# A selective scan with its softplus sum on TensorE, five of eight state pairs multiplied by ScalarE, and deeper rings

## What was changed

The softplus of z is relu(z) plus log(1 + exp(-|z|)), with a correction for what rounding loses in the sum 1 + e. Before, GpSimd made it in three passes of 128x1536 (`make_low`, `make_log`, `make_delta`) and a fourth one made delta x u. Now GpSimd keeps two (`make_low` with the sign turned, `make_du`); TensorE sums `lnx`, `low` and `rl` in `ps_x` by three matmuls with the identity for each of three 512-column parts, and ScalarE drains the sums with the bias that was a pass of its own. Five of eight pairs take B by ScalarE's `outer`, three by VectorE. The steps come in another order: three steps of an `outer` pair, then two of a VectorE pair. The ring of `h` and that of `hc` have six tiles in place of four, and the sum into `ps_y` lags by five steps in place of four. The columns of `h` that the next chunk starts from are copied by ScalarE, each second step, in the place of GpSimd. Small tiles now share one buffer, `yfwd` shares `ysb`, and loads are ordered anew.

```diff
-HRING = 4
+HRING = 6
+CRING = 6
 ARING = 4
-YLAG = 4
+YLAG = 5
+SP_PAIRS = 5
+MUL_PAIRS = NS // QN - SP_PAIRS
...
-            k = i // QSTEPS
-            return k, 2 * k + i % 2, (i % QSTEPS) // 2
+            p, r = divmod(i, DG + 2)
+            if r < DG:
+                return p, r
+            m = 2 * p + r - DG
+            return SP_PAIRS + m // DG, m % DG
...
+                def step_sum(W, k):
+
+                    part = slice(k * MM, (k + 1) * MM)
+                    if k == 0:
+                        pe.wait_ge(soft_act, W * 4 + 4)
+                        wait_alone(pe, prep_step, W * 2 + 1, mark)
+                    pe.matmul(ps_x[:, :], ident[:, :], lnx[:, part], start=True, stop=False)
+                    pe.matmul(ps_x[:, :], ident[:, :], low[:, part], start=False, stop=False)
+                    pe.matmul(ps_x[:, :], ident[:, :], rl[:, part], start=False, stop=True).then_inc(aux_filled, 1)
...
+                        if i in DELTA_AT:
+                            k = DELTA_AT.index(i)
+                            pe.wait_ge(aux_drained, at + (5 + k))
+                            step_sum(U + 2, k)
...
-                    else:
-                        act.wait_ge(soft_act, done + 4)
-                        act.activation(lnx[:, :], lnx[:, :], ACT.Identity, bias=ln1[:, 0:1]).then_inc(soft_act, 1)
+
+                def drain_delta(at, k):
+
+                    act.wait_ge(aux_filled, at + k + 1)
+                    act.activation(ex[:, k * MM:(k + 1) * MM], ps_x[:, :], ACT.Identity, bias=ln1[:, 0:1]).then_inc(aux_drained, 1)
...
+                        if i % 2 and c is not None:
+                            end = 0 if d else CH - 1
+                            k = (i - 1) % HRING
+                            act.activation(carry[:, ds(c * STEPS + (STEPS + i - 1), 2)],
+                                           h[:, k:k + 2, end:end + 1].rearrange("p a n -> p (a n)"), ACT.Copy).then_inc(carried, 1)
+                        n0 = (i + OUT_LEAD) * (SP_PAIRS * OUTS) // STEPS
+                        n1 = (i + 1 + OUT_LEAD) * (SP_PAIRS * OUTS) // STEPS
...
-                        dve.wait_ge(prod_done, s + (1 + YLAG - HRING))
+                        dve.wait_ge(prod_done, s + 1)
...
-                def make_log(W, done):
-                    pool.wait_ge(soft_act, W * 5 + 5)
-                    pool.wait_ge(prep_step, done)
-                    pool.tensor_tensor(low[:, :], lnx[:, :], low[:, :], ALU.subtract).then_inc(prep_step, 1)
-
-                def make_delta(W, done):
-                    pool.wait_ge(prep_step, done)
-                    pool.tensor_tensor(delta[:, :], low[:, :], rl[:, :], ALU.add).then_inc(prep_step, 1)
...
-                            if c is not None:
-                                end = 0 if d else CH - 1
-                                k = i % HRING
-                                pool.tensor_copy(carry[:, ds(c * STEPS + (STEPS + i), 2)],
-                                                 h[:, k:k + 2, end:end + 1].rearrange("p a n -> p (a n)"))
```

More of the change, by code:

```diff
@@ L23 @@
 A_LOG_MAX = 80.0
-HRING = 4
+HRING = 6
+CRING = 6
 ARING = 4
-YLAG = 4
-B_AT, DUT_AT = 6, 7
-X_AT = (14, 16, 18)
+YLAG = 5
+SP_PAIRS = 5
+MUL_PAIRS = NS // QN - SP_PAIRS
+LAST = (20, 21, 23)
+OUT_LEAD = 8
+B_AT, DUT_AT = 5, 6
+DELTA_AT = (10, 12, 14)
+X_AT = (16, 18, 19)
 YFWD_AT = 20
-SOFT_AT = (21, 23, 1, 3, 5)
-LOW_AT, LOG_AT, DELTA_AT, DU_AT = 2, 7, 11, 18
+Y_AT = (2, 3, 5)
+SOFT_AT = (21, 23, 0, 1)
+LOW_AT, DU_AT = 1, 16
+AUX = 11
 F32 = mybir.dt.float32
@@ L47, in scan_phase @@
     NBLK = CH // P
-    QUARTERS = STEPS // QSTEPS
     PACK = CH + MM
-    AUX0 = 14
-    PREP0 = 8
+    OUTS = NBLK * QN
+    AUX0 = 20
+    PREP0 = 4
     with ExitStack() as ctx:
@@ L60, in scan_phase @@
         sel = sb("sel", [P, QD])
-        dt_rows = sb("dt_rows", [RK, CH])
-        dt_fold = sb("dt_fold", [2 * RK, MM])
-        dtw = sb("dtw", [2 * RK, 2 * P])
+        rows = sb("rows", [64 + 2 * RK, CH])
+        dt_rows = rows[0:RK, :]
+        b16 = rows[32:32 + NS, :]
+        dt_fold = rows[64:64 + 2 * RK, 0:MM]
+        dtw = sb("dtw", [64 + 2 * RK, 2 * P])
         dtb = sb("dtb", [P, 2])
-        b16 = sb("b16", [NS, CH])
         rates = [sb(f"rates{i}", [P, STEPS]) for i in range(2)]
@@ L164, in load_rep, with load_c, load_b @@
                         sp.dma_start(dst[n * QD:(n + 1) * QD, :], row).then_inc(signal, 16)
[L166 to L171, removed]
+                def load_c(pair, q, t0):
+                    load_rep(crep[slot(pair)], "c", q, pair * QN, t0, crep_loaded[slot(pair)])
+                def load_b(pair, i, q, t0):
+                    k = (MUL_PAIRS * i + pair - SP_PAIRS) % 2
+                    load_rep(brep[k], "b", q, pair * QN, t0, brep_loaded[k])
                 def store_delta(i):
                     rows = dram["delta"][i]
-                    sp.dma_start(rows[0:P, :], delta[:, 0:CH]).then_inc(delta_stored, 16)
+                    sp.dma_start(rows[0:P, :], ex[:, 0:CH]).then_inc(delta_stored, 16)
                     for k in range(2):
-                        sp.dma_start(rows[P:D, k * MM:(k + 1) * MM], delta[k * 64:(k + 1) * 64, CH:PACK]).then_inc(delta_stored, 16)
+                        sp.dma_start(rows[P:D, k * MM:(k + 1) * MM], ex[k * 64:(k + 1) * 64, CH:PACK]).then_inc(delta_stored, 16)
                 def load_drep(g, i):
@@ L191, in _ @@
                 load_rates(0, 0)
-                for k in range(2):
-                    load_quarter(k, 0, 0)
+                for pair in (0, 5, 1, 6):
+                    load_c(pair, 0, 0)
+                for pair in (5, 6):
+                    load_b(pair, 0, 0, 0)
                 sp.wait_ge(aux_drained, 3)
@@ L217, in _ @@
                     load_dt(2, 2, 0)
+                sp.wait_ge(aux_drained, 17)
+                store_delta(1)
                 def load_yfwd(row, t0):
@@ L222, in load_yfwd, with products, multiplied @@
                     for k in range(2):
-                        sp.dma_start(yfwd[k * QD:(k + 1) * QD, :, :], rows[:, :, ds(t0 + k * MM, MM)]).then_inc(yfwd_loaded, 16)
+                        sp.dma_start(ysb[k * QD:(k + 1) * QD, :, :], rows[:, :, ds(t0 + k * MM, MM)]).then_inc(yfwd_loaded, 16)
                 def turn(U, i, d, before, now, after, second, third):
                     q, od, t0 = after
-                    sp.wait_ge(aux_drained, U * 8 + AUX0)
+                    at = U * AUX + AUX0
+                    def products(step):
+                        sp.wait_ge(prod_done, U * STEPS + (step + 1 + HRING))
+                    def multiplied(pair):
+                        sp.wait_ge(mul_done, U * (MUL_PAIRS * DG) + (pair - SP_PAIRS + 1) * DG)
+                    sp.wait_ge(aux_drained, at)
                     load_dt(*third)
+                    products(2)
+                    load_c(2, *now)
                     sp.wait_ge(y_evacuated, U * 3 + 3)
                     store_y(*before)
[L232 to L236, removed]
+                    products(7)
+                    load_c(7, *now)
+                    multiplied(5)
+                    load_b(7, i, *now)
+                    products(8)
+                    load_c(3, *now)
                     sp.wait_ge(delta_stored, U * 48 + 96)
@@ L240, in turn @@
                     load_rates(od, 1 - i)
-                    sp.wait_ge(aux_drained, U * 8 + (AUX0 + 5))
+                    sp.wait_ge(aux_drained, at + 5)
                     load_xc(second[0], second[2])
                     load_b16(second[1], second[2])
-                    sp.wait_ge(prod_done, U * STEPS + (2 * QSTEPS + YLAG))
-                    load_quarter(3, *now)
-                    sp.wait_ge(prep_step, U * 4 + (PREP0 + 3))
-                    store_delta(i)
[L248 to L251, removed]
+                    if d:
+                        sp.wait_ge(y_stored, U * 32 + 48)
+                        load_yfwd(*now)
+                    products(12)
+                    load_c(0, q, t0)
+                    sp.wait_ge(aux_drained, at + 8)
+                    store_delta(i)
+                    products(14)
+                    load_c(4, *now)
+                    multiplied(6)
+                    load_b(5, 1 - i, q, t0)
+                    products(17)
+                    load_c(5, q, t0)
+                    products(23)
+                    load_c(1, q, t0)
+                    load_c(6, q, t0)
+                    multiplied(7)
+                    load_b(6, 1 - i, q, t0)
                 with sp.Fori(0, B) as b:
@@ L290, in _ @@
                 sp.wait_ge(yfwd_loaded, 32 * (NU // 2))
-                for signal in brep_loaded + crep_loaded:
+                for signal in brep_loaded:
+                    sp.wait_ge(signal, 32 * (MUL_PAIRS * NU // 2 + 1))
+                for signal in crep_loaded:
                     sp.wait_ge(signal, 32 * (2 * NU + 1))
@@ L298, in fill_b @@
                 def fill_b(s, i, parity, made):
```

(90 more changed lines are left out.)

156 lines of the change are left out of this document (74 added, 82 removed).

## The program it belongs to

```python
x_dbl = jnp.einsum('bkdl,kcd->bkcl', xs, xproj_w)
dt, Bmat, Cmat = jnp.split(x_dbl, [R, R + N], axis=2)
delta = jax.nn.softplus(jnp.einsum('bkrl,kdr->bkdl', dt, dtproj_w) + dtproj_b[None, :, :, None])
A = -jnp.exp(A_logs)
def step(h, t):
    u_t, d_t, b_t, c_t = t
    h = jnp.exp(d_t[..., None] * A) * h + (d_t * u_t)[..., None] * b_t[:, :, None, :]
    return (h, jnp.einsum('bkdn,bkn->bkd', h, c_t))
```

## The kernel as it stood

| | |
|---|---|
| time, median of 3 | 9494.47 us (9483.72 to 9508.61) |
| the profiled execution | 9502.19 us, span 9500.6 us |
| VectorE busy | 7943.3 us (84%) |
| TensorE busy (matmul) | 7510.0 us (79%) |
| ScalarE busy | 6144.1 us (65%) |
| GpSimd busy | 6042.3 us (64%) |
| 1920 products with C on GpSimd | 4515.5 us, 2377 ns each |
| 1920 scans on VectorE | 4397.0 us, in two groups (3536.2 and 861.0), about 2.3 us each |

### Its profile

The page is one execution under the profiler, slowest core; times in us unless marked ns, Lnnn a source line. Parts: engine busy times, 40 slices in busy tenths (PEclk is TensorE's granted clock), DMA queues, the critical chain, the costliest instruction groups (busy, mean ns, idle before and its releaser), DMA issues. The chain is left out here.

```text
span 9500.6 us, 120637 instructions
## 1 busy us (share of the span) xinstructions
PE 7510.0 (79%) x32268; PEld 3399.6 (36%) x32268; DVE 7943.3 (84%) x6373; ACT 6144.1 (65%) x10208; POOL 6042.3 (64%) x3262
## 2 busy tenths in 40 slices
PE   8997688787887888878888885698688886867777
PEld 2332344344443444444444442233244443322322
DVE  8896599999999999999999996777399998886455
ACT  2321788888888888888888884311388887112454
POOL 2222799999999999999999990000299997000000
PEclk9998799999999999999999998899799998877777
DMA  1322456565665666556565668311256666110000
GB/s 51 87 69 77 111 142 157 147 150 141 155 152 139 151 152 152 142 141 163 143 147 142 153 158 223 98 28 38 57 147 157 150 149 165 35 47 18 14 15 19
DMA packets 389638, 1087.54 MB, mean 114 GB/s; under 512 B 92696, under 2 KB 95413, under 8 KB 384515
## 3 DMA queue, kind: packets, MB, share of 16 engines
q1 hardware_dynamic: 379652, 1019.76, 43.1%
q0 software_dynamic: 8672, 58.64, 2.4%
q10 hardware_dynamic: 896, 4.72, 0.2%
HBM read 857.33 MB, written 225.53 MB: 114 GB/s over the span
## 5 line engine op out<-in xcount | busy, mean ns | idle before, releaser
L617 POOL TENSOR_TENSOR scan_hc<-scan_h,scan_crep 128x1024 f32<-128x1024 f32 x1920 | 4515.5, 2377 | 85.1 <-PE scan_ps_y L313 64.2
L562 DVE TENSOR_TENSOR_SCAN scan_h<-scan_dA,scan_carry,scan_ps_b 128x1024 f32<-128x1024 f32 x1536 | 3536.2, 2336 | 342.1 <-PE scan_ps_b L305 93.1
L419 ACT ACTIVATE scan_dA<-scan_drep,scan_rates 128x1024 f32<-128x1024 f32 x1928 | 2206.0, 1144 | 734.3 <-DVE scan_h L562 725.5
L313 PE MATMUL scan_ps_y<-scan_hc,scan_sel 128*64 128x512 f32 x7712 | 2094.3, 622 | 2.5 <-POOL scan_hc L617 2.5
L460 ACT ACTIVATE scan_outer<-scan_duT,scan_bT 128x192 f32<-128x192 f32 x5168 | 1970.4, 441 | 0.1
L305 PE MATMUL scan_ps_b<-scan_ident,scan_duT 128*128 128x128 f32 x7696 | 1059.3, 281 | 766.1 <-DVE scan_h L562 766.1
L305 PEld LDWEIGHTS scan_ps_b<-scan_ident,scan_duT 128*128 128x128 f32 x7696 | 837.4, 142 | 1397.8 <-DVE scan_h L562 1351.9
L305 PE MATMUL scan_ps_b<-scan_ident,scan_outer 128*128 128x128 f32 x7696 | 1065.3, 282 | 242.3 <-DVE scan_h L562 144.4
L554 DVE TENSOR_TENSOR scan_ps_b<-scan_ps_b,scan_brep 128x1024 f32<-128x1024 f32 x960 | 1160.0, 1208 | 33.9 <-PE scan_ps_b L305 27.0
L305 PEld LDWEIGHTS scan_ps_b<-scan_ident,scan_outer 128*128 128x128 f32 x7696 | 835.9, 142 | 958.4 <-DVE scan_h L562 543.7
L562 DVE TENSOR_TENSOR_SCAN scan_h<-scan_dA,scan_ps_b 128x1024 f32<-128x1024 f32 x384 | 861.0, 2276 | 128.3 <-PE scan_ps_b L305 91.8
(11 more groups left out here) (220 smaller groups left out, 8068.3 us busy)
## 6 DMA issues: line engine op xcount, KB each, us to landing
scan_crep<-scratch_c SPq DMA_DIRECT2D x1296, 256.0 KB, 4.9
scan_brep<-scratch_b SPq DMA_DIRECT2D x648, 256.0 KB, 6.1
scan_drep<-scratch_delta SPq DMA_DIRECT2D x492, 256.0 KB, 8.5
scratch_y<-scan_ysb SPq DMA_DIRECT2D x164, 384.0 KB, 4.5
scan_xu<-scratch_xc SPq DMA_DIRECT2D x84, 512.0 KB, 7.5
scratch_delta<-scan_delta SPq DMA_DIRECT2D x84, 512.0 KB, 7.4
scan_yfwd<-scratch_y SPq DMA_DIRECT2D x80, 384.0 KB, 7.8
scan_xu<-scratch_xc SPq DMA_DIRECT2D x168, 128.0 KB, 8.4
```

The costliest lines, as they stand in the source:

```text
L313: last = pe.matmul(ps_y[k * QD:(k + 1) * QD, g, :], sel[:, :], hc[:, i % HRING, k * MM:(k + 1) * MM], start=(pair == 0), stop=(pair == 2 * ...
L419: act.activation(dA[:, i % ARING, :], drep[parity][g][:, :], ACT.Exp, scale=rates[parity][:, col:col + 1]).then_inc(exp_done, 1)
L562: dve.tensor_tensor_scan(h[:, i % HRING, step], dA[:, i % ARING, step], ps_b[:, i % 2, step], start, ALU.mult, ALU.add).then_inc(scan_done, 1)
L617: pool.tensor_tensor(hc[:, i % HRING, :], h[:, i % HRING, :], crep[slot][:, :], ALU.mult).then_inc(prod_done, 1)
```

## Measured

Change in run time: +6.3%.

The changed kernel took 10094.55 us (median of 4 runs, 10067.84 to 10106.99) against 9494.24 us: a ratio of 1.0627, 95% interval 1.0601 to 1.0654. It is slower by 600 us where about 125 us less was forecast.

A forecast was written before the change was run, and what follows sets the result against it. ScalarE was to become the bound at 70.6 us a unit; with 0.7 us of waits 71.3, 1.4 less than before. 90 us over 64 units plus 30 to 35 gave about 125 off 9494: 9370 us, range 9240 to 9510.

The forecast's parts named there:

- relieved of 9.3 us a unit: First layer's scan: GpSimd loses two of four 128x1536 passes (3.46 us each) and twelve carry copies (0.196 each).
- a forecast 64: First layer's scan: VectorE falls from 67.6 to 64 us a unit, losing three of twelve products with B, 3.6 us.
- ScalarE rise to 70.6 us a unit and become the bound: First layer's scan: ScalarE goes from 61.9 to 70.6 us a unit and replaces GpSimd's full queue as the floor.
- The loads that the sum starts from: Busy us a unit before, from busy shares: GpSimd 69.3, VectorE 67.6, ScalarE 61.9, TensorE 58.4.
- the additions as priced: ScalarE, per unit: sixteen outer products 6.1 us, twelve copies 2.4 us, three drains for the last softplus pass 0.2 us more.
- 0.7 us of waits: Added per unit for ScalarE's uneven load and the accumulator bank it trades with TensorE, making 71.3 us.
- The copies, taken at 0.196 us each: Twelve carry copies a unit moved to ScalarE, priced as on GpSimd, 2.4 us a unit.
- TensorE gets nine 512-column products and loses nothing, but has room: First layer's scan, per unit: TensorE's added products, given no price, on top of 58.4 us busy.
- The sentence on how the kernel might be slower: Shared-bank handovers make TensorE wait for ScalarE and VectorE for TensorE: 3 us a unit, about 9565 us; slower had chance 0.14.
- The deeper rings: Six-deep rings take waits of VectorE on GpSimd away; no size given.
- The sixteen units of the second layer: Second layer's scan: by estimate the same gain a unit or slightly more, 30 to 35 us in all.

## Afterwards

### Why the prediction was wrong

The main cause, outright: TensorE works its queue in order, and the change put work and waits for ScalarE ahead of the transposes that the scan on VectorE needs next. In the stretch from 3000 to 5000 us, inside the first layer's scan, VectorE's waits for TensorE grew from 1.2 to 11.0 us a unit, more than the 3.0 us of work taken from it, and a unit went from 72.7 to 79.6 us. Two parts make that up. In one, TensorE waits for ScalarE to drain the PSUM bank that the two hand back and forth. With ScalarE's drains of B, of delta x u and of the step product moved to the front of its steps, and no work changed, the kernel went from 10094.55 to 9636.03 us. In the other, the products of the softplus sum themselves stand ahead of the transposes. With two of the three products left out, so without the correction and the relu, it took 9761.23 us. With both edits it took 9326.61 us, 2% below the kernel before, though that kernel leaves out a part of the sum that is needed.

- The forecast had GpSimd bound the kernel before and be relieved of 9.3 us a unit: right in kind. It went from 71.0 to 63.0 us a unit, from 98% busy to 79%, and VectorE from 68.7 to 65.7 for a forecast 64.
- The forecast had ScalarE rise to 70.6 us a unit and become the bound. ScalarE was busy 1757.42 us in 25.1 units, 70.0 us, so the size came out, but in part by luck. The loads that the sum starts from were read from 2000 to 5800 us, and the first layer's scan of the kernel before was over by 5705 us. From 3000 to 5000 us ScalarE had 63.3 us a unit, not 61.9; with the additions as priced that makes 72.0, and with 0.7 us of waits 72.7, which is no gain at all. The copies, taken at 0.196 us each, held ScalarE for about 0.10 us. As the bound ScalarE shows only with both edits: 98% busy in units of 70.7 us.
- "TensorE gets nine 512-column products and loses nothing, but has room": this step failed by its size. The prediction put no price on them. A sum of three products takes 2.68 us, 8.0 us a unit, and TensorE went from 1625.59 / 27.5 = 59.1 to 70.3 us a unit, about 3.3 of that by the lower clock. Room over a unit was also the wrong question: the sum sits between two transposes, TensorE may run only two steps ahead of the scan, and a step of VectorE is as short as 2.3 us. Of the three sums in a unit VectorE waits behind two, 3.6 us a unit together, and behind the other not at all. Two thirds of the sums left out gave 333 us.
- "I add some 0.7 us of waits": this is the step that failed most. ScalarE, the forecast bound, was busy 70.0 of the 79.6 us of a unit, so 9.6 us stood in the place of 0.7, and VectorE waited 11.0 us a unit for TensorE. The sentence on how the kernel might be slower named the mechanism, a TensorE that waits for a lagging ScalarE at the shared bank, but gave it 3 us and a chance of 0.14, and left out that TensorE's clock falls after such a wait: eight transposes took 1.97 us instead of 1.09 for 10 us after a wait of 2.90 us. It also gave no wait to the copies for the next chunk that moved to ScalarE; VectorE now waits 1.3 us a unit for them, and 0.4 with the drains first.
- ScalarE's load was summed over the unit, but its place in the unit decided. Fifteen of its scalings left out at steps 11 to 15 gave 12 us; fifteen left out at steps 1 to 6, ahead of the drain that TensorE waits for, gave 404 us. That ScalarE entered those steps late because the softplus passes now come in three successive steps, with the drains of y behind them, was read from the timeline and not tried alone.
- The deeper rings were to take waits of VectorE on GpSimd away. These went from 27.9 us in 27.5 units to 11.2 in 25.1, little either way, and no run separates the rings from the work that GpSimd lost.
- The sixteen units of the second layer were to give 30 to 35 us, though 1.4 us a unit makes only 22. From its first scan to its last the second layer took 1320.1 us for 1178.4, so it lost 142 us; the first layer lost 451.

Left open: how the cost of a late drain divides between the wait and the lower clock after it; why a unit of the second layer lost more than one of the first, about 9 us for 7; and what the softplus sum would cost if GpSimd made it again beside the rest of the change.

### What to carry to other kernels

When several engines are near full, a sum of busy time per engine gives a floor and not a forecast: look for the in-order queue that feeds the bottleneck and ask, step by step, what stands ahead of the instruction that the bottleneck waits for. Work moved to an engine with free time costs nothing only if it is not placed in front of such an instruction, and an engine that hands a buffer back should do that first in its step, before its long work. Price each moved operation from a row of its own shape before calling it room.

### What the runs showed of the hardware

TensorE's granted clock fell to 0.50, its lower level of 1.2 GHz, after 2.90 us without work, and stayed there for 10 us in which TensorE was busy 9.97 with transposes and sums of the scan. The Trainium skill, page "TensorE: Matmul & The Clock Gate", section "What's actually happening", says that the clock is throttled by default and that activity releases it; the trace agrees with the fall (0.50 behind the gap), and the clock came back to 1.00 only behind those 10 busy us.

A float32 product of 128 rows, 128 output rows and 512 columns took 0.86 to 0.96 us from start to start, while two such products with 64 output rows each (`ps_y`, shown as four records) took 1.08 us together: the pair cost little more than one full product. The Trainium skill, page "FP8 and Floating Point Precision", section "TensorE Precision Notes", counts four passes for a true float32 product; taking a column a cycle at the upper level of 2.4 GHz, that is an estimate of 4 x 512 / 2.4 = 853 ns, and the trace agrees with 0.86 us.

Small instructions on ScalarE are cheap when queued: the copy of two columns is recorded at 192 ns, but in the kernel after the next instruction starts 0.10 us after the copy's own start (3301.68 and 3301.78 us).
